# Context attention of sixteen heads: one query product for two heads, row sums spread over the value rows, one joint projection

**Trace summary.** How to read it: one execution, slowest core, us unless ns; L and a number is a source line. 1 busy time by engine, 2 the same in 40 slices (tenths; PEclk the granted TensorE clock), 3 DMA queues, 4 the chain that set the end, 5 groups by cost and what they waited for, 6 DMA issues and landing times. The chain is left out here.

```text
span 553.0 us, 10541 instructions; the slowest of 8 cores (543.5 to 553.0 us)
## 1 busy us (share of the span) xinstructions
PE 479.1 (87%) x4056; PEld 277.8 (50%) x4056; DVE 328.0 (59%) x732; ACT 309.0 (56%) x496; POOL 313.1 (57%) x241
## 2 busy tenths in 40 slices
PE   6899989868868999999999687986978997998585
PEld 4545445537323555555555376743645453555263
DVE  4588878249558565656571057334737885881474
ACT  5678788732613454535454315244667785887553
POOL 4899977018001987778778900040539999770034
PEclk8799999965569999999999959596979997999699
DMA  6200121050010000000000000001020002220000
GB/s 138 90 3 2 59 86 41 2 107 14 0 40 0 1 1 1 1 0 2 1 0 2 1 12 1 1 2 42 1 62 1 2 3 77 80 63 14 1 1 9
DMA packets 10108, 13.34 MB, mean 24 GB/s; under 512 B 3382, under 2 KB 5569, under 8 KB 9931
## 3 DMA queue, kind: packets, MB, share of 16 engines
q1 hardware_dynamic: 9899, 12.27, 8.5%
q10 hardware_dynamic: 160, 0.41, 0.3%
HBM read 12.54 MB, written 0.13 MB: 23 GB/s over the span
## 5 line engine op out<-in xcount | busy, mean ns | idle before, releaser
L748 DVE TENSOR_REDUCE a_mx<-a_ps_m 128x1 f32<-128x512 f32 x192 | 122.7, 685 | 37.8 <-PE a_ps_m L507 37.0
L635 ACT ACTIVATE a_prob<-a_ps_s 128x1024 f32<-128x1024 f32 (+1 forms) x112 | 105.2, 958 | 23.8 <-PE a_ps_s L464 20.9
L1403 DVE TENSOR_REDUCE a_mx<-a_ps_m 128x1 f32<-128x400 f32 (+1 forms) x128 | 69.0, 570 | 41.2 <-PE a_ps_m L1283 39.9
L1346 ACT ACTIVATE a_prob<-a_ps_s 128x1024 f32<-128x1024 f32 (+1 forms) x56 | 53.5, 961 | 52.2 <-PE a_ps_s L1260 52.0
L1453 POOL TENSOR_TENSOR a_sum_w<-a_sum_w,a_prob 128x1024 f32<-128x1024 f32 x32 | 75.2, 2351 | 8.7 <-ACT a_prob L1346 4.9
L507 PE MATMUL a_ps_m<-a_k,a_q 128*128 128x512 f16 (+1 forms) x256 | 71.3, 343 | 0.4 <-DVE a_mx L748 0.3
L464 PE MATMUL a_ps_s<-a_q,a_k 128*128 128x512 f16 (+1 forms) x208 | 64.3, 387 | 7.4 <-ACT a_prob L635 4.3
L484 PE MATMUL a_ps_o<-a_prob,a_v 128*9 128x128 f32 (+1 forms) x1664 | 55.3, 276 | 0.0
L484 PEld LDWEIGHTS a_ps_o<-a_prob,a_v 128*9 128x9 f32 (+1 forms) x1664 | 41.0, 91 | 17.6 <-issue 16.3
L1272 PE MATMUL a_ps_o<-a_prob,ctx_v 128*64 128x256 f32 (+1 forms) x416 | 48.7, 383 | 0.0
L1449 POOL TENSOR_TENSOR a_sum_w<-a_prob 128x1024 f32<-128x1024 f32 x8 | 18.8, 2347 | 47.3 <-ACT a_prob L1346 47.3
(11 more groups left out here) (387 smaller groups left out, 850.8 us busy)
## 6 DMA issues: line engine op xcount, KB each, us to landing
a_raw_w<-in_f_wg SPq DMA_DIRECT2D x7, 256.0 KB, 4.6
a_raw_w<-in_f_wu SPq DMA_DIRECT2D x7, 256.0 KB, 3.1
a_raw_w<-in_f_wd SPq DMA_DIRECT2D x7, 256.0 KB, 3.2
weights<-in_f_we SPq DMA_DIRECT2D x1, 512.0 KB
weights<-in_a_wq SPq DMA_DIRECT2D x1, 512.0 KB, 5.6
weights<-in_a_wo SPq DMA_DIRECT2D x1, 512.0 KB, 8.4
weights<-in_f_w SPq DMA_DIRECT2D x2, 256.0 KB, 2.7
ctx_v<-in_ctxV SPq DMA_DIRECT2D x1, 416.0 KB, 5.4
```

The lines of the kernel that those rows point to most:

```text
L635: nc.scalar.activation(prob[0:n, m % PB, 0:width], op["slot"][0:n, 0:width], ACT.Exp).then_inc(ex, 1)
L748: nc.vector.reduce_max(mx[:, op["par"], op["j"], op["piece"]:op["piece"] + 1], bank[:, 0:n], AX.X).then_inc(mr, 1)
L1346: nc.scalar.activation(prob[0:n, m % PB, 0:width], ps_s[m % SB][0:n, 0:width], ACT.Exp).then_inc(ex, 1)
L1403: nc.vector.reduce_max(mx[:, op["q"], op["j"], op["piece"]:op["piece"] + 1], ps_m[(op["count"]["mm"] - 1) % MB][:, 0:n], AX.X).then_inc(mr, 1)
```

**Timings so far.**

- time before, median of 3: 552.36 us (551.91 to 553.78)
- profiled execution, slowest core: span 553.0 us
- busy: TensorE, VectorE, ScalarE, GpSimd: 479.1, 328.0, 309.0, 313.1 us
- additions of `O` (L1432), first and last group start: 208.7 and 322.1 us
- L1432 addition 128x128, from PSUM, x32: mean 344 ns
- L1413 subtraction of `Q1D` 64x512, x8: mean 740 ns
- L1350 cast of the queries 128x512, x8: mean 597 ns
- L1403 maximum of 128x400, x96: mean 570 ns
- L1458 and L1464, GpSimd's short sums, x8 each: mean 1268 and 1267 ns
- L1621, wqk out of PSUM, 128x1024, x2: mean 1021 ns
- L1632, wvo out of PSUM, 64x512, x4: mean 588 ns

**Task.**

```python
def _L1_xattn_ref(q, kv, Wq, Wk, Wv, Wo, bo):
    ...
    qh = (q @ Wq).reshape(B, N, NUM_HEADS, HEAD_DIM).transpose(0, 2, 1, 3)
    kh = (kv @ Wk).reshape(B, M, NUM_HEADS, HEAD_DIM).transpose(0, 2, 1, 3)
    vh = (kv @ Wv).reshape(B, M, NUM_HEADS, HEAD_DIM).transpose(0, 2, 1, 3)
    scores = jnp.einsum('bhnd,bhmd->bhnm', qh, kh) * scale
    attn = jax.nn.softmax(scores, axis=-1)
    out = jnp.einsum('bhnm,bhmd->bhnd', attn, vh)
    out = out.transpose(0, 2, 1, 3).reshape(B, N, INNER)
    return out @ Wo + bo
...
x = x + _L0_ffn_ref(_layernorm(x, axis=-1), ...)
x = x + _L1_xattn_ref(_layernorm(x, axis=-1), ctx_512, ...)
x = x + _L1_ffn_ref(_layernorm(x, axis=-1), ...)
```

**Change tried.** The queries of two heads, 64 features each, come from one product, one head in rows 0 to 63 and the other in rows 64 to 127. ScalarE casts them in four pieces, so that each head's queries stand in both halves of the rows, and VectorE takes the remainders in two. The row sums are multiplied with a block of ones 64 wide, so that each head's sum stands in its 64 value rows; VectorE inverts them in two halves and multiplies the value rows with them. The projection then sums over both heads in its 128 rows and is added to the state once. `wqk` and `wvo` are stored at half their size, and a clearing of `wvo` on GpSimd in the first layer goes away.

```diff
--- before.py
+++ after.py
@@ -826,8 +826,6 @@
                     if op["g"] == 0:
                         for n in range(1, G):
                             nc.gpsimd.memset(q16[:, n, :, :], 0.0).then_inc(zeroed, 1)
-                        if first:
-                            nc.gpsimd.memset(g.wvo[:, :, :, :], 0.0)
                 elif k == "KD":
                     i, n = 2 * op["g"] - 2 + op["half"], HALVES[op["half"]][1]
 
@@ -1185,7 +1183,7 @@
         mx, negm = sb("mx", [P, QT, HG, NP_]), sb("negm", [P, QT, HG], F16)
         prob = sb("prob", [P, PB, 2 * N])
         sum_w, total = sb("sum_w", [P, 2, 2 * N]), sb("total", [P, 2, N])
-        acc, rec = sb("acc", [P, 2, S]), sb("rec", [P, 2, QT, HG])
+        acc, rec = sb("acc", [P, 2, S]), sb("rec", [P, 2, S])
         warm = sb("warm", [P, 1])
         ps_s, ps_m = [pb(f"ps_s{i}", [P, 2 * N]) for i in range(SB)], [pb(f"ps_m{i}", [P, 512]) for i in range(MB)]
         ps_o, ps_w = pb("ps_o", [P, 512]), pb("ps_w", [P, 512])
@@ -1193,7 +1191,8 @@
         rstd_done, xn_done, turned, xnT_done = sem("rstd_done"), sem("xn_done"), sem("turned"), sem("xnT_done")
         qk, ex, pv, mm, mr, nm = sem("scores"), sem("exped"), sem("pv"), sem("maxmm"), sem("maxed"), sem("negmax")
         mj, mf, qc = sem("side"), sem("side_free"), sem("q_cast")
-        ac, xs, sp_ = sem("acc_out"), sem("x_added"), sem("summed")
+        ac, sp_ = sem("acc_out"), sem("summed")
+        inverted, normed = sem("inverted"), sem("normed")
 
         LEAD = 4.5
         timed = []
@@ -1210,12 +1209,13 @@
             after = [6.6] * 4 + ([12.6] * 3 if s < G - 1 else [10.55, 10.55, 12.6])
             for k in range(NCH):
                 timed += [(base + 2 * k - 2, dict(kind="S", chunk=k, queries=q2, **f)), (base + after[k], dict(kind="PV", chunk=k, **f))]
-            timed += [(base + KT - 0.35, dict(kind="A", **f)), (base + KT + 3.2, dict(kind="N", **f)), (base + KT + 11.2, dict(kind="O", **f))]
+            timed += [(base + KT - 0.35, dict(kind="A", **f)), (base + KT + 3.2, dict(kind="N", half=0, **f)), (base + KT + 4.3, dict(kind="N2", half=1, **f)),
+                      (base + KT + 5.4, dict(kind="AN", **f)), (base + KT + 11.2, dict(kind="O", **f))]
         timed += [(KT * (1 + s) + 1, dict(kind="H", part=s)) for s in range(4)]
         incs = {"H": {}, "S": dict(qk=1, ex=1), "PV": dict(pv=1), "M": dict(mm=1, mr=1), "MF": dict(nm=1),
-                "Q1": dict(mj=1, mf=1, qc=1), "Q1D": {}, "Q2": dict(mj=1, mf=1), "A": dict(ac=1),
-                "N": dict(mj=1, mf=1), "O": dict(mj=1, mf=1, xs=QT * HG)}
-        plan = Plan(timed, incs, dict(qk=0, ex=SB, pv=PB, mm=0, mr=MB, nm=0, mj=0, mf=1, qc=0, ac=0, xs=0))
+                "Q1": dict(mj=1, mf=HG, qc=2 * HG), "Q1D": {}, "Q2": dict(mj=1, mf=1), "A": dict(ac=1),
+                "N": dict(mj=1), "N2": dict(mf=1), "AN": {}, "O": dict(mj=1, mf=1)}
+        plan = Plan(timed, incs, dict(qk=0, ex=SB, pv=PB, mm=0, mr=MB, nm=0, mj=0, mf=1, qc=0, ac=0))
         sides = {(op["kind"], op["s"]): op for op in plan.steps if op["kind"] in ("N", "O")}
 
         def height(op):
@@ -1286,14 +1286,13 @@
                         keep_busy()
                 elif k in ("Q1", "Q2", "N", "O"):
 
-                    pe.wait_ge(mf, at(op, "mf", 1))
+                    pe.wait_ge(mf, at(op, "mf", incs[k].get("mf", 0)))
                     if k == "Q1":
                         if op["s"] == 0:
 
                             pe.wait_ge(xnT_done, 1)
-                        for j in range(HG):
-                            r = nc.tensor.matmul(ps_w[:, j * S:(j + 1) * S], wqk[:, op["s"] * HG + j, :, :].rearrange("p k c -> p (k c)"),
-                                                 g.xnT[:, 0, :], start=True, stop=True)
+                        heads = wqk[:, op["s"] * HG:(op["s"] + 1) * HG, :].rearrange("p j c -> p (j c)")
+                        r = nc.tensor.matmul(ps_w[:, 0:S], heads, g.xnT[:, 0, :], start=True, stop=True)
                     elif k == "Q2":
 
                         pe.wait_ge(nm, at(op, "nm"))
@@ -1304,16 +1303,15 @@
                     elif k == "N":
 
                         pe.wait_ge(sp_, (op["s"] + 1) * SUMS)
+                        for j in range(HG):
+                            r = nc.tensor.matmul(ps_w[DC * j:DC * j + DC, 0:S], g.ones[:, 0:DC], total[:, op["par"], j * S:(j + 1) * S],
+                                                 start=True, stop=True)
+                    elif k == "O":
+
+                        pe.wait_ge(normed, op["s"] + 1)
                         for q in range(QT):
-                            for j in range(HG):
-                                c0 = j * S + q * P
-                                r = nc.tensor.matmul(ps_w[:, q * HG + j:q * HG + j + 1], total[:, op["par"], c0:c0 + P], g.ones[:, 0:1], start=True, stop=True)
-                    elif k == "O":
-
-                        pe.wait_ge(ac, op["s"] + 1)
-                        for q in range(QT):
-                            r = nc.tensor.matmul(ps_w[:, q * HG * D:(q + 1) * HG * D], acc[:, op["par"], q * P:(q + 1) * P],
-                                                 wvo[:, op["s"], :, :].rearrange("p j d -> p (j d)"), start=True, stop=True)
+                            r = nc.tensor.matmul(ps_w[:, q * D:(q + 1) * D], acc[:, op["par"], q * P:(q + 1) * P],
+                                                 wvo[:, op["s"], :], start=True, stop=True)
                     r.then_inc(mj, 1)
 
             plan.run(emit)
@@ -1347,7 +1345,9 @@
                 elif k == "Q1":
 
                     act.wait_ge(mj, at(op, "mj"))
-                    nc.scalar.activation(q_a[:, op["par4"], :], ps_w[:, 0:N], ACT.Copy).then_inc(qc, 1)
+                    for j, half in ((0, 0), (1, 1), (0, 1), (1, 0)):
+                        nc.scalar.activation(q_a[DC * half:DC * half + DC, op["par4"], j * S:(j + 1) * S],
+                                             ps_w[DC * j:DC * j + DC, 0:S], ACT.Copy).then_inc(qc, 1)
                 elif k == "Q2":
 
                     act.wait_ge(mj, at(op, "mj"))
@@ -1408,32 +1408,32 @@
                     nc.vector.tensor_reduce(negm[:, :, :], mx[:, :, :, :], AX.X, ALU.max, negate=True).then_inc(nm, 1)
                 elif k == "Q1D":
 
-                    dve.wait_ge(qc, at(op, "qc"))
-
-                    nc.vector.scalar_tensor_tensor(q_b[0:DC, op["par4"], :], q_a[0:DC, op["par4"], :], g.cols[0:DC, 5:6],
-                                                   ps_w[0:DC, 0:N], ALU.mult, ALU.add).then_inc(mf, 1)
+                    for j in range(HG):
+
+                        dve.wait_ge(qc, at(op, "qc", HG - 1 - j))
+                        nc.vector.tensor_tensor(q_b[0:DC, op["par4"], j * S:(j + 1) * S], ps_w[DC * j:DC * j + DC, 0:S],
+                                                q_a[DC * j:DC * j + DC, op["par4"], j * S:(j + 1) * S], ALU.subtract).then_inc(mf, 1)
                 elif k == "N":
 
                     dve.wait_ge(mj, at(op, "mj"))
-                    nc.vector.reciprocal(rec[:, op["par"], :, :].rearrange("p q j -> p (q j)"), ps_w[:, 0:QT * HG]).then_inc(mf, 1)
+                    nc.vector.reciprocal(rec[:, op["par"], 0:P], ps_w[:, 0:P]).then_inc(inverted, 1)
+                elif k == "N2":
+                    nc.vector.reciprocal(rec[:, op["par"], P:S], ps_w[:, P:S]).then_inc(mf, 1)
+                elif k == "AN":
+
+                    dve.wait_ge(inverted, op["s"] + 1)
+
+                    dve.wait_ge(mf, at(op, "mf"))
+
+                    dve.wait_ge(ac, op["s"] + 1)
+                    nc.vector.tensor_tensor(acc[:, op["par"], :], acc[:, op["par"], :], rec[:, op["par"], :], ALU.mult).then_inc(normed, 1)
                 elif k == "O":
 
                     dve.wait_ge(mj, at(op, "mj"))
-
-                    dve.wait_ge(mf, at(sides["N", op["s"]], "mf"))
                     if op["s"] == 0:
 
                         dve.wait_ge(xn_done, NT + 1)
-                    for j in range(HG):
-                        for q in range(QT):
-                            if j or op["s"]:
-
-                                dve.wait_ge(xs, op["s"] * QT * HG + j * QT + q - 1)
-                            r = nc.vector.scalar_tensor_tensor(g.x[:, q, :], ps_w[:, (q * HG + j) * D:(q * HG + j + 1) * D],
-                                                               rec[:, op["par"], q, j:j + 1], g.x[:, q, :], ALU.mult, ALU.add).then_inc(xs, 1)
-
-                    dve.wait_ge(xs, (op["s"] + 1) * QT * HG)
-                    dve.sem_inc(mf, 1)
+                    nc.vector.tensor_tensor(g.xb[:, 0, :], ps_w[:, 0:S], g.xb[:, 0, :], ALU.add).then_inc(mf, 1)
 
             plan.run(emit)
 
@@ -1618,8 +1618,7 @@
 
                 act.wait_ge(next_fold, 1)
                 for k in range(2):
-                    r = nc.scalar.activation(g.wqk[:, k * 8:(k + 1) * 8, :, :],
```

(8 more changed lines are left out.)

**After the run.** Change in run time: +0.59%.

| | before | after |
|---|---|---|
| time, median of 20 runs each | 553.84 us | 556.96 us |
| ratio, after to before | | 1.0059 (95% interval 1.0044 to 1.0075) |
| span of the eight cores in the profiled execution | 543.5 to 553.0 us | 548.6 to 552.5 us |
| changed layer, mean of the eight cores | 168.7 us | 171.7 us |

Two of the 20 executions of each kernel are 15 us or more longer (the changed kernel's with a lower clock on one die), and the ratio leaves such slow ones out. The layer is taken from the start of its first statistics to the start of the next layer's. Over the cores it takes 168.4 to 169.0 us before and 171.2 to 172.6 us after, so it is longer on every core.

A forecast was written before the change was run, and what follows sets the result against it. TensorE was taken to set the pace in the sixteen-head context attention. 552.4 us less 10.5 for shorter products plus 2.5 for added costs, with a fraction from shorter weight evictions left out, gave 544.5 us, range 540.5 to 549.5.

The forecast's parts named there:

- What leaves TensorE's queue is worth its full length: Mid-attention, TensorE busy 14.21 of 14.50 us: products removed from its queue were claimed to save their whole duration.
- 1.3 to 1.4 us a step: Claimed saving from shorter query, row-sum and projection products on TensorE, 10.5 us over eight steps.
- The step of 16.2 us: Length taken for one of the attention's eight steps before the change, from which 1.3 to 1.4 us would go.
- the 1.5 us set aside for waits on it: GpSimd's sums, 14.3 us a step, were close under the new step, so some waits would pass to it: about 1.5 us.
- The failed step: Two wide reciprocals on VectorE, 128 elements about 0.96 us, giving it about 13 us of work in a 14.8 us step.
- The end of the layer: Last step's open chain: reciprocals and multiplication, about 2.3 us, against shorter products and one addition, 0 to +1 us.
- 0.9 us were allowed for the casts: ScalarE's one query cast of 0.60 us becomes four of up to 0.38 us: 0.9 us more, in full only in the head.
- The terms against the gain: Added costs: casts in the head 0.9 us, last step's chain 0 to +1 us, waits on GpSimd about 1.5 us.
- The strongest counter-case: Reciprocal near 1 us delays maximum reductions, likewise subtractions; TensorE waits over 2 us a step, about 558 us; slower: 0.07.

**Why the prediction was wrong.**

The forecast was 544.5 us, 7.9 us less than the 552.36 us known then; the changed kernel took 556.96 us against 553.84, a ratio of 1.0059.

**The main cause: two reciprocals of 128x128, 0.95 and 0.93 us, in VectorE's queue between the row sums and the next query product.** In every steady step TensorE then needs 1.45 us instead of 0.35 for the two products whose row maxima VectorE takes, just ahead of the next query product: it waits 0.26 us for one of their banks, then 0.51 us for the bank that the reciprocals still read. The steady step grew from 18.12 to 18.37 us. With the reciprocals cut to 4 columns it was 17.15 us, and the layer 162.9 us instead of 171.7. So they cost 1.22 us a step, and the rest of the change gives back only 0.97. With the sums, the division and the projection changed alone the step was 18.80 us, with the query part alone 17.69.

The Trainium skill, page "TensorE: Matmul & The Clock Gate", section "Architectural detail: the array is 16× 32×32, not 1× 128×128", says that VectorE takes its instructions strictly first in, first out; the timelines agree, as a maximum of 0.51 us stands behind a reciprocal while TensorE waits for it.

**The second cause, in the head: the granted clock.** One cast of 0.60 us became four in 1.59 us, so TensorE's pause ahead of the last product for a row maximum of the first step grew from 1.18 to 2.02 us. Between 0.1 and 2.9 us after its end the granted clock fell from 1.00 to 0.50, on all eight cores, for 3.4 or 6.8 us. The head, from the layer's first statistics to its first row sums, grew from 40.3 to 42.2 us. With the query part alone, cores without the fall kept their 40.3 us; with products that compute nothing used put into the pause, which left 0.72 us of it, six of eight cores kept the clock at 1.00 and the layer was 1.4 us shorter. Why two still lost it is open.

The sum for the layer: 1.9 us in the head, 5 steady steps x 0.25 us = 1.2 us, and 0.15 us less at its end, where shorter products outweigh the reciprocals. That is 3.0 us, 168.7 to 171.7 us. The kernel's median rose by 3.1 us, but so close a match is in part luck: in the two profiled executions the mean of the eight cores rose only from 549.5 to 550.7 us. From the first statistics of the last attention layer to the end it was 143.9 us instead of 145.5, where the granted clock was low for 3.4 us around 465 us on every core, against 6.8 us on seven of eight before.

Step by step:

- "What leaves TensorE's queue is worth its full length" held as long as nothing else changed: 17.15 us with short reciprocals is 0.97 us under the 18.12 of before. It did not hold once the change put 1.9 us of reciprocals ahead of a wait of TensorE.
- "1.3 to 1.4 us a step" was too high; with the reciprocals out of the way it is 0.97 us. From start to next start the queries took 0.86 us before and 0.43 where they do not wait, the projection 0.86 and 0.45, the sums 0.81 and 0.59, together 1.06 us, and 0.09 is lost in the pair of maximum products ahead of the sums (0.54 against 0.45 us). The durations in the timeline, 1.02, 1.03 and 0.95 us, contain the end of the last product, which overlaps the next one.
- The step of 16.2 us was the mean distance of the eight groups of additions to the state. The first four distances are 18.12 us, but the last three are 17.1, 14.7 and 9.1, since the last steps have no maxima and the last projection follows its row sums sooner. The steady step is 18.12 us, so GpSimd's 14.3 us were never close, and the 1.5 us set aside for waits on it were not needed.
- The failed step: the reciprocals entered the sum only in the last step's chain, and at nothing in the steady steps, because VectorE's work, put at about 13 us, fits into a step. Their duration was costed right, 0.96 us forecast and 0.95 measured, but in each steady step they cost 1.22 us of TensorE's time. VectorE was busy for 12.1 of 18.36 us there, which says nothing of what stands ahead of which wait. The casts, put at up to 0.38 us each, measured 0.38 and cost the steady steps nothing.
- The end of the layer, put at 0 to +1 us, came out 0.2 us shorter.
- In the head 0.9 us were allowed for the casts. It cost 1.9 us, and the clock, which was not considered, is the reason; where the clock held, the casts cost it nothing.
- The terms against the gain, 0.9, 0 to 1 and 1.5 us, add up to 2.4 to 3.4 us, and the sum used 2.5. That is less than 1 us of a miss of 12.
- The strongest counter-case named the right mechanism, a reciprocal that holds up the maxima, with over 2 us a step and 558 us. It was 1.2 us a step, so its time came near only because the gain it was set against was too large as well. All outcomes slower than before were given 7 in 100.

**What to carry to other kernels.**

Where one engine sets the pace and others serve it through queues in order, a long instruction moved to a server costs as much as it delays the next thing the pace-setter waits for, however idle the server is on average. So put each new instruction into the timeline: what stands behind it in its queue, how many banks TensorE can run ahead, and which bank it keeps from being written again. Moving it was no remedy here, where one PSUM bank passes through all side products: at the one other place tried, the row sums waited 1.27 us for the readers of the queries instead. And compare a layer's length on all cores beside the kernel's time, since most of a gain of 8.8 us in one layer was lost to the lower clock of a later one.

**What the runs showed of the hardware.**

- A pause of TensorE of 2.02 us in the head was followed by a fall of the granted clock, 0.1 to 2.9 us after its end, on eight of eight cores; with the reciprocals shortened or the row sums moved, which leaves the pause as it is, on seven, and with the query part of the change alone on five. A pause of 1.18 us there was followed by none on the sixteen cores of the two kernels that had it. The length of the pause is not all: with filler products 0.72 us were left of it, and two of eight cores fell, three of eight with short reciprocals as well. The Trainium skill, page "TensorE: Matmul & The Clock Gate", section "What's actually happening", says that the activity monitor runs freely and does not start with the kernel. The traces agree: in the same program some cores show the fall and some do not.
- The clock of a later layer depends on what went before. The wide attention, which is the next attention layer and has unchanged code, took 26.5 to 29.4 or 34.5 to 37.5 us, and where it was long the granted clock was at 0.50 for 27 or 34 us on end. It took 34.5 us or more on 7 of 8 cores with short reciprocals, on 3 with the filler products, on 3 with both, on 2 with the query part alone, on 1 with the row sums moved, and on none before the change, after it or with the sums, the division and the projection alone. A layer that was 8.8 us shorter thus gave 2.25 us of kernel time (556.96 to 554.71). Why those cores tip over is open; with short reciprocals they are the ones that lost the clock in the head, with the filler or the query part alone they are among those that kept it.
- The reciprocal grows by 6.2 ns an element (183 ns at 4 elements, 951 at 128).
- The multiplication of `acc` by `rec`, 128x256 from SBUF, took 0.42 us with GpSimd idle in the last step, and 0.80 us in six of eight steps, in which one of GpSimd's sums was running when it started. It took 1.68 to 1.92 us in seven of eight steps with short reciprocals, where it starts earlier in such a sum. In each case it ended 0.3 us after that sum, as at 237.70 us after one from 235.08 to 237.43. So here its length is set by the sum that it meets. The Trainium skill, page "GPSIMD Engine Reference", table of the engine's figures, says that GpSimd's SBUF interfaces are shared with VectorE, with contention where VectorE has two SBUF inputs; this one has two, and the trace agrees. No run isolates it.
